# A norm's negative mean from VectorE, and its bias on GpSimd in one product instead of two

**Profile.** How to read it: one execution, slowest core, us unless ns; L and a number is a source line. 1 busy time by engine, 2 the same in 40 slices (tenths; PEclk the granted TensorE clock), 3 DMA queues, 4 the chain that set the end, 5 groups by cost and what they waited for, 6 DMA issues and landing times.

```text
span 976.6 us, 24173 instructions
## 1 busy us (share of the span) xinstructions
PE 870.5 (89%) x7033; PEld 702.0 (72%) x7033; DVE 726.8 (74%) x1866; ACT 579.6 (59%) x963; POOL 506.4 (52%) x454
## 2 busy tenths in 40 slices
PE   4847657569899999999999999999999998999994
PEld 3424425336688887878787888888888887888883
DVE  5777797869969897988798988869876635555541
ACT  4686666436657666675667586656655544555441
POOL 3031744633546574758385756656667543433333
PEclk9857567579999999999999999999999999999998
DMA  8262552424365546554645555455646565434410
GB/s 255 59 188 87 154 166 74 108 68 100 95 95 116 87 108 90 131 91 96 108 108 93 113 101 93 99 80 101 101 100 112 85 144 80 71 55 65 68 20 1
DMA packets 160187, 96.79 MB, mean 99 GB/s; under 512 B 105664, under 2 KB 153664, under 8 KB 160064
## 3 DMA queue, kind: packets, MB, share of 16 engines
q0 software_dynamic: 35040, 42.63, 25.5%
q1 hardware_dynamic: 125024, 52.59, 22.4%
HBM read 41.73 MB, written 46.88 MB: 91 GB/s over the span
## 4 chain that ended last, share of the span: by engine, by line
PE 60%; DVE 15%; ACT 7%; issue 5%; POOL 5%; DMA 3%; SPq 2%; DVEq 1%; POOLq 0%; ACTq 0%
PE HB L1361 10%; PE HB L1364 10%; PE HB L1362 9%; PE HB L1394 5%; PE HB L1398 5%; PE HB L1396 5%; PE PG L1318 3%; PE PM L1286 3%; PE PG L1319 2%; PE PG L1321 2%; DVE stats L834 2%; ACT rbuf L645 2%; PE PU L1263 2%; PE PU L1264 2%; PE PU L1265 2%
## 5 line engine op out<-in xcount | busy, mean ns | idle before, releaser
L609 POOL DMA_INDIRECT out<-stage,tb x142 | 233.0, 1641 | 170.7 <-ACT stage L740 93.4
L1361 PE MATMUL HB<-stage,w1h 128*128 128x256 f16 x1136 | 281.6, 275 | 6.9 <-DVE stage L1075 4.0
L1362 PE MATMUL HB<-stage,w1h 128*128 128x256 f16 x1136 | 281.5, 275 | 0.0
L1364 PE MATMUL HB<-stage,w1l 128*128 128x256 f16 x1136 | 218.8, 275 | 0.0
L1075 DVE SCALAR_TENSOR_TENSOR stage<-HB,up_scale,stage 128x512 f32<-128x512 f32 x142 | 106.2, 748 | 123.9 <-ACT stage L723 119.6
L586 POOL TENSOR_TENSOR rstd<-var,mhalf 128x4 f32<-128x4 f32 x48 | 66.0, 1375 | 244.0 <-DVE var L914 123.7
L576 POOL DMA_INDIRECT placed_rows<-rbuf,slot x128 | 158.6, 1239 | 40.1 <-issue 35.5
L723 ACT ACTIVATE stage<-HB,w_inv 128x512 f32<-128x512 f32 x142 | 97.4, 686 | 101.9 <-PE HB L1364 100.9
L731 ACT CAST stage<-stage 128x512 f16<-128x512 f32 x142 | 87.4, 615 | 79.2 <-DVE stage L1075 79.2
L1361 PEld LDWEIGHTS HB<-stage,w1h 128*128 x1136 | 112.1, 99 | 27.5 <-issue 10.1
L1362 PEld LDWEIGHTS HB<-stage,w1h 128*128 x1136 | 112.0, 99 | 17.3
(11 more groups left out here) (201 smaller groups left out, 1580.0 us busy)
## 6 DMA issues: line engine op xcount, KB each, us to landing
xa<-placed_rows SPq DMA_DIRECT2D x284, 64.0 KB
xb<-x SPq DMA_DIRECT2D x16, 512.0 KB, 4.7
stage<-w_t SPq DMA_DIRECT2D x8, 1024.0 KB, 5.0
xb<-bout POOLq DMA_DIRECT2D x16, 512.0 KB, 6.2
out<-xb SPq DMA_DIRECT2D x16, 512.0 KB, 3.0
stage<-w_t SPq DMA_DIRECT2D x8, 512.0 KB, 5.9
placed_rows<-pad_row SPq DMA_DIRECT2D x9, 266.0 KB, 4.3
out<-stage,tb POOLq DMA_INDIRECT x142
```

What stands on the lines that cost most here:

```text
L609: pool.indirect_dma_start(out=out_rows, out_offset=bass.IndirectOffsetOnAxis(ap=tb_token[n][:, g, :], axis=0), in_=y_out[i][:, g, :], in_o ...
L1361: pe.matmul(out_ap, w1h[:, k, cols], xt[i][:, k, :], start=(k == 0), stop=False)
L1362: pe.matmul(out_ap, w1h[:, k, cols], xt[i][:, KD + k, :], start=False, stop=False)
L1364: ins = pe.matmul(out_ap, w1l[:, k, cols], xt[i][:, k, :], start=False, stop=(k == KD - 1))
```

**Timings so far.**

- time, median of 3 runs: 972.09 us (971.07 to 974.79)
- profiled execution, its own time: 978.37 us
- its span: 976.6 us
- busy share of the span: PE 89%, DVE 74%, ACT 59%, POOL 52%
- PE busy from 130 to 200 us, of 70 us: 47.09 us, granted clock 0.65
- PE busy from 300 to 400 us, of 100 us: 99.28 us, granted clock 1.00
- chain that ended last: PE 60%, DVE 15%, ACT 7%, POOL 5%
- POOL, first product of a norm (L587): 48 times, 15.0 us in all, 312 ns mean
- POOL, second product of a norm (L588): 48 times, 16.8 us in all, 350 ns mean
- POOL L588 that starts at 63.42 us: 0.99 us
- DVE L933 near the fourth norm of a residual: starts at 174.56 us, 2.35 us
- load of an expert's w1 (1024 KB): 5.0 us from issue to landing

**Reference program.**

```python
x = L0_attn_x
x = x + _L0_attn_ref(_layernorm(x, axis=-1), ...)   # layer_norm, W_in, linear scan, gate, W_out, layer_norm
x = x + _L0_ffn_ref(_layernorm(x, axis=-1), ...)    # router, top 2 of 8 experts, silu(gate) * up, W2

def _layernorm(x, axis=-1, eps=1e-05):
    m = jnp.mean(x, axis=axis, keepdims=True)
    v = jnp.var(x, axis=axis, keepdims=True)
    return (x - m) / jnp.sqrt(v + eps)
```

**Patch.** VectorE writes the negative of the four means into a tile of its own, right ahead of the variance, in each of the three norms. GpSimd multiplies that by the root and has the bias; the product mean times root and the product of that with -1 are gone, and with them one wait of GpSimd on itself. 48 norms are made in all.

```diff
@@ tiles
-        mr = sb("mr", [P, 3, CT])
+        less_mean = sb("less_mean", [P, 3, CT])
@@ roots, GpSimd
                 own[n].step(pool.tensor_tensor(rstd[:, n, :], var[:, n, :], mhalf[:], ALU.pow))
-                own[n].step(pool.tensor_tensor(mr[:, n, :], mv[:, n, :, 0], rstd[:, n, :], ALU.mult))
-                pool.tensor_tensor(nmr[:, n, :], mr[:, n, :], minus1[:], ALU.mult).then_inc(sem_rstd, 1)
+                pool.tensor_tensor(nmr[:, n, :], less_mean[:, n, :], rstd[:, n, :], ALU.mult).then_inc(sem_rstd, 1)
@@ input_stats, VectorE
                 norm_stats(ch_a, 0, xb[b % NX])
+                dve.tensor_scalar(less_mean[:, 0, :], mv[:, 0, :, 0], -1.0, None, ALU.mult)
                 dve.tensor_scalar(var[:, 0, :], mv[:, 0, :, 1], (1.0 + LN_EPS) / X_SCALE ** 2,
@@ residual_stats, VectorE
                 norm_stats(ch_r, 2, xr)
+                dve.tensor_scalar(less_mean[:, 2, :], mv[:, 2, :, 0], -1.0, None, ALU.mult)
                 dve.tensor_scalar(var[:, 2, :], mv[:, 2, :, 1], 1.0 / X_SCALE ** 2, LN_EPS / X_SCALE ** 2,
@@ out_stats, VectorE
                 norm_stats(ch_c, 1, o)
+                dve.tensor_scalar(less_mean[:, 1, :], mv[:, 1, :, 0], -1.0, None, ALU.mult)
                 dve.tensor_scalar(var[:, 1, :], mv[:, 1, :, 1], o_eps[:, 0:1], None, ALU.add).then_inc(s_c_var, 1)
```

**Estimate beforehand.** PE bounds the kernel from about 300 us, before that a chain of waits through the residual's norm; 1.8, 1.0, 2.3 and 0.8 us less 1.2 us sum to 4.7 us, so 967.5 us, 8 chances in 10 for 962.5 to 972.5.

**Effect.** Faster: a run takes 0.91% less time than it did.

The changed kernel takes 964.82 us (median of 4 runs, 963.22 to 966.05) against 973.44 us before (median of 4, 971.07 to 975.97). The ratio is 0.9909, 95% interval 0.9883 to 0.9934: faster by 0.91%, 8.6 us between the two medians. The prediction was 967.5 us, worked out from the 972.09 us that stood then as the time before.

A forecast was written before the change was run, and what follows sets the result against it.

The forecast's parts named there:

- The main cause: Residual's norms of the weight preparation: with one product, the bias is there about 2.2 us earlier, as VectorE's long operation ends.
- the norm near 63 us: Residual's norm near 63 us: its second product takes 0.99 us, so dropping it gives about 1.0 us.
- the norms near 98 and 136 us: Two residual's norms beside VectorE's long operations: only some 0.9 us each reaches the end, 1.8 us together.
- the norm near 174 us: Residual's norm near 174 us: no load follows, the product slips in 0.03 us ahead of the long operation; 2.3 us go.
- later norms up to 300 us: Some four later norms on the chain before 300 us give 0.2 us each, 0.8 us.
- later norms from 300 to 720 us: From about 300 us on PE is busy 99.28 of 100 us and bounds the kernel; an earlier bias buys nothing.
- VectorE's added operations: Each like its 0.17 us neighbour, largely overlapped; 1.2 us taken off for a dozen or more on the chain.
- the cap by a transfer: Near 98 us: weights' load issued at 100.78 us needs about 5.0 us, so ScalarE's squares move only some 0.9 us.
- the prediction's way to a slower kernel: Shifted order, product near 174 us caught too, clock (0.65 from 130 to 200 us) falls further: about 974 us; slower 0.07.
- an earlier bias buys nothing once PE is saturated: From about 300 us on PE is busy 99.28 of 100 us, so an earlier bias there gains nothing.

**Why the prediction was right in direction and half in size.**

**The main cause, as forecast.** The kernel became faster (ratio 0.9909, interval 0.9883 to 0.9934) because three early norms of the residual, near 98, 136 and 174 us, lose a GpSimd product that stood waiting beside long VectorE operations, 2.2 us each time; the one near 60 us gave next to nothing. With the change made in those four of the 48 norms alone the kernel took 968.19 us against 973.42 (ratio 0.9942, 0.9921 to 0.9964). That the wait is VectorE's doing is shown as well: with both products kept, and VectorE's weight work held back until they were through, the products took 0.20 us each instead of 2.34 and 2.19, and the kernel took 961.07 us (the root, GpSimd's operation ahead of the products, fell from 3.08 to 1.01 us near 60 us there too). The Trainium skill, page "SBUF — State Buffer", section "Who interferes with whom", says that a VectorE instruction with two inputs in SBUF and a GpSimd instruction that reads SBUF exclude each other, and that the one issued first keeps the shared interface to its end. The trace agrees: the long operation reads two tiles of SBUF, started 0.06 us ahead of the product and kept its 2.35 us, while the product ended 0.05 us after it. Near 62 us the start times do not tell which goes first: a product that starts 0.17 us ahead of VectorE's scan took 0.31 us in some traces and 1.38 us in others.

**The forecast of 967.5 us** held the measured 964.82 us in its range (962.5 to 972.5), but it promised 4.7 us and 8.6 came, and it gave a gain of over 0.5% only 0.45. That the time was missed by 2.7 us and not by 3.9 is luck: it was counted from 972.09 us, and the kernel before took 973.44 us beside the changed one. By the starts of the router's matmuls in the two profiles:

| step | forecast | came |
|---|---|---|
| the norm near 63 us | 1.0 us | 0.2 us, of which 0.14 were there ahead of it |
| the norms near 98 and 136 us | 1.8 us | 3.25 us |
| the norm near 174 us | 2.3 us | 1.85 us |
| later norms up to 300 us | 0.8 us | 0.97 us |
| later norms from 300 to 720 us | 0 | 1.46 us |
| VectorE's added operations | -1.2 us | contained in the lines above |
| up to 720 us | 4.7 us | 7.7 us |

**The step that failed first: the cap by a transfer.** The prediction let the norms near 98 and 136 us give only 0.9 us each, since a load of weights issued at 100.78 us takes 5.0 us and ScalarE's squares follow at 106.94 us. That load does not feed those squares. There are two staging buffers, and the squares read the one loaded a turn earlier: after the change they start at 104.62 us, before a load issued at 100.7 us could have landed. The squares moved by 2.32 us, the full product.

**A cost left out of the sum: the clock.** It stood only in the prediction's way to a slower kernel. The norms near 98 and 136 us each brought ScalarE's norm forward by 2.3 us, and between the two 1.2 us went back. The granted clock rose from 0.50 to full at about 118.1 us before and after the change, though PE had its work 2.3 us earlier; so more of the same matmuls ran at the lower level (0.42 us each instead of 0.27).

**That an earlier bias buys nothing once PE is saturated, the prediction's reason to put the norms behind 300 us at nothing, was wrong.** PE busy 99 of 100 us still leaves it short waits for the norm. The longest waits of PE between 500 and 545 us, before and then after:

```profile
PE PU L1277 <- ACT rbuf L645: 1.4, 1, 1.4
```

```profile
PE PU L1279 <- ACT rbuf L644: 0.6, 1, 0.6
```

0.8 us came from this one place, and 0.2 us each ahead of the ninth, eleventh and sixteenth sequences. With the change in the other 44 norms only, the stretch from the seventh to the sixteenth sequence took 409.73 us instead of 411.04, as with the whole change (409.58), while the change in the four early norms alone left it at 411.34 us. By time those 44 norms were not told from nothing (ratio 0.9988, 0.9958 to 1.0018); a likely reason, not shown, is that VectorE's additions are paid there too.

**VectorE's cost was set too low.** Put in alone it cost 0.27% (interval 0.07 to 0.46%), some 2.6 us, where 1.2 were taken off. Part is the 0.07 us of each operation. Another part is in that trace the norm near 62 us, whose first product took 1.38 us, held up by VectorE's scan, where in the kernel before it took 0.31 us, and 1.7 us of a lower clock from 537 to 540 us. The whole change met the same 1.38 us, and that is why this norm gave 0.2 us instead of 1.0. The added operation is not enough to bring it about: with the change in the four early norms it stood there too, and the product took 0.31 us. What decides it stays open.

**The norm near 174 us** was predicted to slip in ahead of the long operation, and it did (0.20 us; ScalarE's norm started 5.6 us earlier than before, 2.2 us more than one norm earlier). Only 1.85 us of those 2.2 reached the next router's matmuls. What lay behind it then was VectorE's own weight work: PE's next step there now waits 0.18 us for VectorE, where it waited for nothing before.

**What stays open.** In the two profiles 5.6 us more fall away behind 720 us: 4.0 us are one wait of PE for VectorE, which had itself waited for a tile's routing weights, and 1.7 us the lower clock right behind it. The wait was 4.0 us in the trace of the kernel before, 3.1 us with four norms changed and 2.9 us with VectorE held back; it was 1.0 us with 44 norms changed, and absent with the whole change and with VectorE's part alone. So in the three traces without VectorE's added operation in the late norms the stretch from the sixteenth router's matmuls to the end takes 255.3 to 256.4 us, and in the three with it 250.8 to 252.0 us, whatever GpSimd does; why was not tried. Little of it is in the times: the profiled executions of the first three kernels took 3.1 to 4.9 us more than the medians of their kernels, those of the other three from 1.4 us less to 1.5 us more, and the medians before and after differ by 8.6 us in all against 7.7 us at 720 us.

**What to carry to other kernels.**

A tiny operation on GpSimd has no price of its own beside VectorE: look at its duration place by place (0.20 us in most places, 2.34 us where a long VectorE instruction began 0.06 us earlier) and look up what VectorE does at that moment. Before taking one operation out, try to move the pair out of the way: waits on VectorE of 0.48 us near 95 us and 1.68 us near 61 us, with both products kept, went with a gain of 1.3%, where removing a product gave 0.9%. And look for what an earlier start runs into: the clock kept 1.2 us of one gain, and another product, near 155 us, was stretched to 2.31 us in place of one that had gone. Before capping a gain by a transfer, follow which buffer the waiting operation reads; with two buffers the load issued just before it is for the next turn.

**What the runs showed of the hardware that was not expected.**

- The start times of a trace do not always tell which engine goes first. Near 62 us the same product took 0.31 us (before, with four norms changed, with 44 changed) or 1.38 us (with the whole change, with VectorE's part alone). In all five traces it started while a weight operation of VectorE still ran, and VectorE's scan started 0.16 to 0.17 us after it.
- The rise of PE's granted clock from 0.50 to full came at about 118.1 us in both profiles, though the work in front of it had moved by 2.3 us, so an earlier start of PE's work was in part spent at 1.2 GHz.
- One wait of PE cost more than its length. In the kernel before, PE stood idle for 3.95 us up to 810.6 us, and the granted clock was 0.51 from 811.0 to 814.5 us, with matmuls of 0.42 us instead of 0.27: 4.0 us of waiting and 1.7 us of slower work.
